# Four column tiles for the value products, plain fp32 key and value projections, and denominators gathered by TensorE

## What was changed

The value products use four column tiles of 32 instead of two of 64, each over 56 columns and not 112: 16 products per chunk, where there were 8. Keys and values are one fp32 product per half of the contraction, of the context as it was loaded (three context buffers, where there were two); the splits on ScalarE, VectorE and GpSimd are gone. The value bias is no longer added to the values: it goes once through the output projection into `bo_bc`. Saving the values and the weighed sums moves from VectorE to ScalarE, as plain copies. The denominators, which lie on the partitions next to their numerators, are brought over by three products a row (`denominators`). Queries are cleaned in four pieces and not one by one.

```diff
-TAILS = 2
+TAILS = 3
...
-            def save_output(b):
-                dve.wait_ge(pv_done, (b + 1) * TC)
-                own_blocks(o_sb[:, b % 2], o_extra[:, b] if b else None, step).then_inc(o_saved, 1)
...
+            def save_output(b):
+                act.wait_ge(pv_done, (b + 1) * TC)
+
+                after(act, aoT_ready, b - 1)
+                after(act, den_psum, b - 1)
+                nc.scalar.copy(o_sb[:, b % 2], o_psum).then_inc(o_saved, 1)
...
+            def values(v, part):
+                act.wait_ge(v_psum, v * 2 + part + 1)
+
+                after(act, pv_done, (v - 1) * TC)
+                if part == 0:
+                    copy_values(KC, V_BANK[0], v % 2, 0, 2).then_inc(v_ready, 1)
+                else:
+                    copy_values(KC + 1, V_BANK[1], v % 2, 2, 1).then_inc(v_ready, 1)
...
-                for y in range(2):
-                    for q in range(2):
-                        rows, other = (slice(GR * q + PAIR * k, GR * q + PAIR * (k + 1)) for k in (y, 1 - y))
-                        d = o_sb[other, b % 2, y]
-                        ins = nc.vector.scalar_tensor_tensor(out=rden[rows], in0=d, scalar=1e-8, in1=d, op0=ALU.mult, op1=ALU.add)
-                step(ins)
-                step(nc.vector.reciprocal(rden[:], rden[:]))
-                at = slice(b * S, (b + 1) * S)
-                step(nc.vector.tensor_tensor(aoT[:, :, at], o_sb[:, b % 2, 0], rden[:], ALU.mult))
-                for q in range(2):
-                    rows = slice(GR * q + PAIR, GR * (q + 1))
-                    nc.vector.tensor_tensor(aoT[rows, :, at], o_sb[rows, b % 2, 1], rden[rows], ALU.mult).then_inc(aoT_ready, 1)
+                step(nc.vector.scalar_tensor_tensor(out=own[:], in0=o_sb[:, b % 2, 0], scalar=side_sb[:, 0:1], in1=o_extra[:, b, 0],
+                                                    op0=ALU.mult, op1=ALU.add))
+                step(nc.vector.scalar_tensor_tensor(out=own[:], in0=o_sb[:, b % 2, 1], scalar=side_sb[:, 1:2], in1=own[:],
+                                                    op0=ALU.mult, op1=ALU.add))
+                dve.wait_ge(den_psum, b + 1)
+                nc.vector.reciprocal(rden[:], den_bank).then_inc(den_read, 1)
+                dve.wait_ge(den_read, b + 1)
+                nc.vector.tensor_tensor(aoT[:, :, b * S:(b + 1) * S], own[:].rearrange("p (j s) -> p j s", j=KH),
+                                        rden[:].rearrange("p (j s) -> p j s", j=KH), ALU.mult).then_inc(aoT_ready, 1)
...
-                terms = [(w[:, 0, k, js], c[:, k]) for k in range(KH)
-                         for w, c in ((wkv_hi, hi), (wkv_hi, lo), (wkv_lo, hi))]
-                for i, (w, c) in enumerate(terms):
-                    ins = mm(PS[:, j, 0:KP], w, c, start=(i == 0), stop=(i == len(terms) - 1))
+            def key_products(j, ctx, columns):
+                for k in range(KH):
+                    ins = mm(PS[:, j, 0:columns], wk_sb[:, k, j * 128:(j + 1) * 128], ctx[:, k, 0:columns], start=(k == 0), stop=(k == KH - 1))
...
-                for i, (x, w) in enumerate(terms):
-                    ins = mm(dst, x, w, start=(i == 0), stop=(i == len(terms) - 1))
+            def value_products(c, rows, dst, ctx):
+                for k in range(KH):
+                    ins = mm(dst, ctx[:, k, c * KC:c * KC + rows], wv_sb[:, k], start=(k == 0), stop=(k == KH - 1))
...
-                        for q in range(2):
-                            ins = mm(PS[GR * q:GR * (q + 1), O_BANK, (y * KH + j) * PR:(y * KH + j + 1) * PR],
-                                     v[0:rows, j * 2 + q, y:y + 2].rearrange("p y d -> p (y d)"), p[0:rows, q * 2 + y, j],
+                        for r in range(ROW_TILES):
+                            ins = mm(PS[r * RT:(r + 1) * RT, O_BANK, (y * KH + j) * S:(y * KH + j + 1) * S],
+                                     v[0:rows, j * ROW_TILES + r, 2 * y:2 * y + 2].rearrange("p a d -> p (a d)"),
+                                     p[0:rows, r, j, y * S:(y + 1) * S],
...
+            def swap_products(out, extra):
+
+                for y in range(2):
+                    ins = mm(den_bank, swap_sb[:, y], out[:, y], start=(y == 0), stop=(y == 1 and extra is None))
+                if extra is not None:
+                    ins = mm(den_bank, ident[:], extra[:, 1], start=False, stop=True)
+                return ins
...
+            def denominators(b):
+                pe.wait_ge(o_saved, b + 1)
+                token_bank_next(den_read, b + 1)
+                swap_products(o_sb[:, b % 2], o_extra[:, b]).then_inc(den_psum, 1)
...
             def side(u, hc):
                 v = u + 1
                 t = finished_tile(u - 2)
+                if hc == 0:
+                    if u == 1:
+                        project_bias()
+                    denominators(u - 1)
```

More of the change, by code:

```diff
@@ L347, in load_tail @@
             def load_tail(b):
-                after(sp, cT_ready, b - TAILS + 1)
+                after(sp, v_psum, 2 * (b - TAILS + 1))
                 sp.dma_start(ctx_tail[:, b % TAILS, :, 0:TAIL], tail_in[b]).then_inc(tail_loaded[b % TAILS], 16)
@@ L397, in _ @@
             loads += [((b - 3, 3 + k), 0, (load_head, b, k)) for b in range(2, B) for k in range(KH)]
-            loads += [((b - TAILS - 1, 0), 0, (load_tail, b)) for b in range(2, B)]
+            loads += [((b - TAILS, 0) if b >= TAILS else (-1, 0), 0, (load_tail, b)) for b in range(2, B)]
             for _, _, (load, *which) in sorted(loads, key=lambda x: x[:2]):
@@ L542, in exps, with copy_values @@
                 exponentials(chunk_rows(c), p_sb[:, n % 3], u, HT * TC + c).then_inc(exp_done, 1)
+            def copy_values(rows, bank, buf, c0, chunks):
+                return nc.scalar.copy(v_sb[0:rows, buf, c0:c0 + chunks, :, 0:4:3],
+                                      PS[0:rows, bank, 0:chunks * H].rearrange("p (c g y d) -> p c g y d", c=chunks, g=PAIRS, y=2))
+            def values(v, part):
[10 more added lines that the diff above has]
+                nc.scalar.copy(o_sb[:, b % 2], o_psum).then_inc(o_saved, 1)
             def tokens_turned(t):
@@ L585, in turned_saved @@
                 nc.scalar.copy(xT[:, :, cols], src).then_inc(xT_ready, 1)
[L587 to L590 removed]
             def first_side(hc):
[L593 to L594 removed]
                 if hc == 1:
                     turned_saved(2, QUERIES[1], token_columns(TT))
+                    values(0, 1)
                     sum_head(1, 0)
@@ L603, in first_side @@
                     keys(1, 1)
-                    virtual_key_hi(1)
                 if hc == 4:
+                    values(1, 0)
                     sum_head(2, 0)
@@ L608, in first_side @@
                     turned_saved(4, QUERIES[3], token_columns(TT + S))
+                    values(1, 1)
                     sum_head(2, 1)
@@ L619, in side @@
                     tokens_turned(t)
+                if hc in (3, 4) and v < B:
+                    values(v, hc - 3)
                 if hc in (3, 4) and u + 2 < B:
@@ L651, in _ @@
             exps(0)
+            values(0, 0)
             sum_head(0, 1)
@@ L656, in _ @@
                 first_side(2 * c + 1)
+            save_output(0)
             act.wait_ge(flag_ready, 1)
             branch_to_general(act, "act")
-            context_hi(2)
             for u in range(1, B):
                 for c in range(TC):
+                    if u > 1 and c == 0:
+                        save_output(u - 1)
                     if u * TC + c + 1 < B * TC:
@@ L791, in virtual_key @@
                 dve.wait_ge(tail_loaded[v % TAILS], 16 * (v // TAILS + 1))
-                dve.wait_ge(cT_ready, max(v - TAILS, min(v, TAILS - 1)) + 1)
+                if v < 2:
+                    dve.wait_ge(k_psum, 2 * (v + 1))
+                else:
+                    after(dve, v_psum, 2 * (v - TAILS + 1))
                 nc.vector.tensor_scalar(ctx_tail[:, v % TAILS, :, TAIL], head_sum[:, v], keep[:, 0:1], None, ALU.mult
                                         ).then_inc(sum_ready, 1)
[L797 to L805, removed]
-                dve.wait_ge(v_psum, v * 2 + part + 1)
-                after(dve, pv_done, (v - 1) * TC)
-                if part == 0:
-                    ins = save_values(V_BANK[0], KC, v % 2, 0, bv_bc, 2)
-                else:
-                    ins = save_values(V_BANK[1], KC + 1, v % 2, 2, bv_cnt, 1)
-                ins.then_inc(v_ready, 1)
             def queries_saved(cols, src, number):
@@ L820, in queries_saved, with queries_cleaned @@
                                         ALU.add).then_inc(q_saved, 1)
-            def queries_cleaned(b, ready, step=step):
-                cols = slice(b * S, (b + 1) * S)
-                dve.wait_ge(q_saved, QUERIES_OF[b] + 1)
-                after(dve, qT_ready, min(b, 3))
-                clean(qT[:, :, cols], q_raw[:, :, cols], clean_a, clean_m, ready, step)
+            def queries_cleaned(i, ready, step=step):
+                cols = QUERIES[i]
```

(90 more changed lines are left out.)

159 lines of the change are left out of this document (54 added, 105 removed).

## The program it belongs to

```python
# x [8,56,256], ctx [8,1500,256]; 16 heads of 16; 64 experts, 6 of them per token, F = 96
xn = layernorm(x)
q, k, v = clean(xn @ Wq.T + bq), clean(ctx @ Wk.T + bk), clean(ctx @ Wv.T + bv)
scores = clip(q @ k.T / 4, -50, 50);  scores = where(mask, scores, -50)
probs = softmax(scores); probs = probs / (probs.sum(-1) + 1e-8)
delta = clip(rs, 0, 0.3) * clean((probs @ v) @ Wo.T + bo)
x = x + layernorm(delta) * gamma + beta
# then x = x + MoE(layernorm(x)): sigmoid scores, top 4 of 8 groups, top 6 experts,
# a capacity of 48 tokens per expert, silu(gate) * up, down, and one shared expert
```

## Baseline

| | |
|---|---|
| time, median of 3 (lowest to highest) | 202.56 us (201.88 to 204.68) |
| profiled execution, its own time | 203.75 us |
| its span on the slowest core | 201.6 us |
| TensorE products busy | 151.5 us (75%) |
| VectorE busy | 138.5 us (69%) |
| ScalarE, GpSimd busy | 84.3 us, 33.3 us |
| value products L1170 | 384 records, 25.5 us |
| key and value projections L1143, L1152 | 24.1 us, 25.4 us |
| VectorE: values saved L799, 8 of each | 689 ns and 420 ns |
| VectorE: blocks picked out of PSUM L840, L842 | 442 ns, 451 ns |
| VectorE: denominators moved L856, 32 times; reciprocal L858 | 268 ns; 853 ns |
| VectorE: quotients L860 (8 times), L863 (16 times) | 276 ns, 269 ns |
| GpSimd: low part of the context L435 | 1,778 ns |
| ScalarE: high part of the context L521 | 818 ns |

### One profiled run, no edit

The page is one execution under the profiler, slowest core; times in us unless marked ns, Lnnn a source line. Parts: engine busy times, 40 slices in busy tenths (PEclk is TensorE's granted clock), DMA queues, the critical chain, the costliest instruction groups (busy, mean ns, idle before and its releaser), DMA issues.

```text
span 201.6 us, 3712 instructions; the slowest of 8 cores (195.2 to 201.6 us)
## 1 busy us (share of the span) xinstructions
PE 151.5 (75%) x1380; PEld 113.4 (56%) x1380; DVE 138.5 (69%) x433; ACT 84.3 (42%) x133; POOL 33.3 (17%) x38
## 2 busy tenths in 40 slices
PE   0578959468592979699949999994997525658992
PEld 0477858356382857476639668664855303534661
DVE  2764683349857974989975499995399899884500
ACT  2228733174216257455533745752243672241000
POOL 2524011028004021200420120222000112100000
PEclk9999979969669699999996999999799985585899
DMA  6894858999633204942893195392059996000000
GB/s 115 237 301 131 178 38 240 316 350 327 227 112 118 76 10 121 354 154 100 262 375 123 27 337 239 50 339 84 3 190 299 323 312 284 5 0 0 3 0 23
DMA packets 11015, 34.18 MB, mean 170 GB/s; under 512 B 1978, under 2 KB 5248, under 8 KB 10992
## 3 DMA queue, kind: packets, MB, share of 16 engines
q1 hardware_dynamic: 10150, 33.70, 52.6%
q10 hardware_dynamic: 842, 0.18, 0.6%
HBM read 33.82 MB, written 0.06 MB: 168 GB/s over the span
## 4 chain that ended last, share of the span: by engine, by line
DVE 26%; PE 17%; issue 10%; POOL 4%; ACT 2%; DVEq 0%; POOLq 0%
PE PS L1444 6%; PE PS L1152 3%; PE PS L1170 3%; POOL rstd L420 2%; DVE rden L856 2%; POOL room_r L435 2%; DVE rden L858 2%; DVE top_g L913 2%; DVE score L910 1%; DVE biased L911 1%; DVE v_sb L799 1%; PE PS L1260 1%; DVE room_p L831 1%; ACT room_x L513 1%; ACT room_p L533 1%
## 5 line engine op out<-in xcount | busy, mean ns | idle before, releaser
L533 ACT ACTIVATE room_p<-PS,sc_bias,sc_scale 125x896 f32<-125x896 f32 (+1 forms) x24 | 26.4, 1098 | 31.9 <-PE PS L1161 31.9
L1143 PE MATMUL PS<-room_r,room_w 128*128 128x376 f32 x96 | 24.1, 396 | 8.6 <-POOL room_r L435 5.5
L1170 PE MATMUL PS<-room_p,v_sb 125*64 125x112 f32 (+1 forms) x384 | 25.5, 278 | 2.6 <-DVE room_b L842 1.7
L1170 PEld LDWEIGHTS PS<-room_p,v_sb 125*64 125x64 f32 (+1 forms) x384 | 21.2, 148 | 9.0 <-issue 3.6
L1143 PEld LDWEIGHTS PS<-room_r,room_w 128*128 128x128 f32 x96 | 19.0, 222 | 12.5 <-POOL room_r L435 7.8
L1152 PE MATMUL PS<-room_w,room_r 128*125 128x256 f32 (+1 forms) x144 | 25.4, 331 | 0.0
L420 POOL TENSOR_TENSOR rstd<-var_eps,neg_half 112x1 f32<-112x1 f32 (+2 forms) x13 | 9.0, 689 | 98.4 <-DVE var_eps L746 98.4
L831 DVE TENSOR_SCALAR room_p<-room_p 125x896 f32<-125x896 f32 (+1 forms) x24 | 22.4, 933 | 2.4 <-ACT room_p L533 2.0
L1260 PE MATMUL PS<-w_raw,ownT 128*64 128x384 f32 x128 | 23.0, 494 | 0.0
L1152 PEld LDWEIGHTS PS<-room_w,room_r 128*125 128x125 f32 (+1 forms) x144 | 21.8, 223 | 1.9 <-issue 1.0
L513 ACT ACTIVATE room_x<-room_x 128x1125 f32<-128x1125 f32 x16 | 18.2, 1139 | 9.0 <-DMA room_x<-in_head 9.0
(11 more groups left out here) (145 smaller groups left out, 217.9 us busy)
## 6 DMA issues: line engine op xcount, KB each, us to landing
w_raw<-in_wgu SPq DMA_DIRECT2D x16, 768.0 KB, 7.9
room_x<-in_head SPq DMA_DIRECT2D x16, 562.5 KB, 4.8
w_raw<-in_wd SPq DMA_DIRECT2D x4, 768.0 KB, 7.1
room_x<-in_tail SPq DMA_DIRECT2D x8, 375.0 KB, 8.5
room_x<-in_wd SPq DMA_DIRECT2D x2, 768.0 KB, 9.5
room_p<-in_wd SPq DMA_DIRECT2D x2, 768.0 KB, 11.5
x_sb<-in_x SPq DMA_DIRECT2D x1, 448.0 KB, 9.6
room_a<-in_wq SPq DMA_DIRECT2D x1, 256.0 KB, 3.0
```

What stands on the lines that cost most here:

```text
L533: return nc.scalar.activation(p[0:rows].rearrange("p r j x -> p r (j x)"), score_banks(rows), ACT.Exp, bias=sc_bias[0:rows, b, chunk:chunk ...
L1143: ins = mm(PS[:, j, 0:KP], w, c, start=(i == 0), stop=(i == len(terms) - 1))
L1170: ins = mm(PS[GR * q:GR * (q + 1), O_BANK, (y * KH + j) * PR:(y * KH + j + 1) * PR], v[0:rows, j * 2 + q, y:y + 2].rearrange("p y d -> p ( ...
```

## Expected

The prediction took TensorE and VectorE as both nearly full in the steady rows; 202.6 us less 4 (split-context waits), 1 (end chain) and 2 (seven middle rows) was rounded to 196 us, range 189 to 203 us, 8 times in 10.

## Timing with the edit

Faster: a run takes 6.0% less time than it did.

The kernel takes 189.7 us (median of 4 runs, 188.7 to 190.12) against 202.22 us before (median of 4): a ratio of 0.940 with a 95% interval of 0.929 to 0.951, so 12.5 us or 6% faster. Medians are taken over all executions of a kernel; some executions on eight cores run some per cent longer, and the ratios and their intervals leave these out. The profiled execution took 189.81 us, its slowest core 187.7 us.

A forecast was written before the change was run, and what follows sets the result against it.

The forecast's parts named there:

- the step that weighed the gains and losses: The forecast's closing sum over the whole kernel: 202.6 - 4 - 1 - 2, rounded to 196 us.
- the seven rows after the first: The seven middle rows: TensorE's 2.2 us idle of 20 shrinks, its work grows 1 us a row; 2 us gained net.
- Which engine sets the rows: Steady rows: TensorE busy 17.8 us and VectorE 18.8 us over 20 us; whichever is relieved, the other is next.
- VectorE: Per row it loses saved values, PSUM blocks, moved denominators and quotients: 3 us of about 15.
- GpSimd: GpSimd loses 1.8 us of work; no effect of that on VectorE was forecast.
- The pace of the narrow value products: Value products, 32 records a chunk at some 33 ns: 1.05 us against 0.92 us, plus 3 us over 24 chunks.
- the slower outcome of 207 us: Narrow records at 40 ns: 1.28 us a chunk, plus 8.6 us, TensorE sets the rows; slower by over 2% had 0.11.
- Plain fp32 against three fp32r products: Projections on TensorE cost about the same: key half 1.37 against 1.30 us, values of two chunks 1.6 against 1.76 us.
- The denominators: Moving denominators by TensorE adds six records a row, about 0.6 us, 4.5 us in all.
- The start: TensorE's waits for the split context go, at the start above all: 4 us of the 5.5 gained.
- The end: The chain after the last chunk shortens by 1 us.

## Afterwards

### Why the prediction was right in direction and range, and half the size

The forecast was 196 us with a range of 189 to 203 us; the kernel takes 189.7 us where it took 202.2 us, at the lower edge of the range. The direction held. What failed is the step that weighed the gains and losses: 6.6 us were expected and 12.5 us came. That the range held the time, by 0.7 us, is owed to its width and partly to luck, as errors in the sum stood against each other: 4 us were expected at the start and 1 us at the end, where nothing came, and 2 us in the seven rows after the first, where the traces show 14.1 us.

**The main cause.** Before, TensorE stood idle for 8.0 us of the 69.0 us of rows 3 to 6, and now for none of 59.75 us. Of these 8.0 us it had waited 5.5 us for the end of VectorE's chain of a row (clip of the exponentials, weighed sums, denominators, token statistics, normalised tokens) and 1.7 us for an earlier link of it, the weighed sums. The chain lasted 9.1 us at the end of row 3 and now lasts 5.3 us. Two things had made it long: 2.0 us in which the clip was held up while GpSimd formed the low part of the context (2.61 us for a clip that takes 0.63 us), and some 2 us of moving sums and denominators on VectorE. Behind the waits TensorE's granted clock fell, too: its mean in rows 3 to 6 was 0.95 before and is 1.00 after, worth some 3.4 us (an estimate, 5% of 69.0 us). Either half of the change brought the whole gain: with the plain projections alone, which take away the subtraction, the kernel took 190.0 us; with everything but them, which shortens the rest of the chain, 188.4 us. (That second kernel also has the narrow value products; no run changed the sums and denominators alone.) And a subtraction of the old size put back on GpSimd, whose result nobody reads, took the kernel from 190.0 us to 203.4 us; 2.25 us a row put on VectorE itself took it to 207.0 us.

- *Which engine sets the rows.* The forecast had TensorE and VectorE "both nearly full" and took 0.3 us off each middle row, because TensorE's work would grow as its idle time shrank. This is the step that failed: rows 3 to 6 gave 2.3 us each. Its idle time of 2.2 us in 20 us was read as a reserve shared by many waits, while it was mostly one chain, and all of it went. Its work grew, but by less than the 1 us a row that was forecast: over the four rows 3.4 us of denominators and 3.1 us of plain projections against 4.0 us less of value products, 2.5 us in all. With the 3.4 us that the lower clock had cost, which the forecast put at nothing, this gives 8.0 + 3.4 - 2.5 = 8.9 us; 9.2 us were measured.
- *VectorE.* It was forecast to lose 3 us a row. Its busy time in rows 3 to 6 fell from 54.5 to 34.6 us, 5.0 us a row. Two terms were missing: the operations held up by GpSimd, and the cleaning of the queries, some 1.0 us in each of three of these rows before, which stands in none of them now.
- *GpSimd.* The forecast noted that GpSimd loses 1.8 us a row and gave that no effect on VectorE. The row that told was on the page: 24 clips of nearly one size at 933 ns in the mean, where single ones take 0.62 us. The Trainium skill (SBUF — State Buffer, section "SBUF: two separate sides") has VectorE and GpSimd share a pair of ports under an exclusive lock, where the other waits for a whole instruction of the one that started first. The trace agrees on the wait: the clip of 2.61 us ended 0.5 us after GpSimd's subtraction of 1.78 us. On who wins it does not bear the rule out: the record of the clip starts 0.3 us before that of the subtraction, and yet the clip was the one held up.
- *The pace of the narrow value products.* Expected: 1.05 us a chunk, slower than 0.92 us, which made them a cost of 3 us; the slower outcome of 207 us stood on 1.28 us. Measured: 0.53 us, 17 ns a record, a saving of 0.39 us a chunk and near the halving by columns that the forecast had named and set aside. The error was to take the 40 ns of the scores for an issue pace. Their weights have 125 columns, those of the new value products 32, and a weight load took 205 ns in the one and 113 ns in the other. The Trainium skill (TensorE: Matmul & The Clock Gate, section "LDWEIGHTS (loading the stationary operand)") makes the load proportional to the columns of the weights and not to their rows; these two lengths agree in direction, not in proportion. That the load sets the pace is not shown: the moving columns differ as well, 112 and 56. With two column tiles of 64 put back, in a kernel that leaves part of the weighed sums out of its output, rows 3 to 6 took 63.8 us and not 59.75 us, the kernel 193.8 us (190.5 to 194.8).
- *Plain fp32 against three fp32r products.* "About the same": a key half 1.46 us (1.37 us forecast, 1.3 us before), two chunks of values 1.73 us (1.6 us forecast). Small errors that add up: with everything changed but the split kept, TensorE was busy 56.6 us in rows 3 to 6, 3.1 us less than after. Plain projections cost TensorE that and win only by what they free elsewhere.
- *The denominators.* 0.6 us a row forecast, 0.85 us measured: six records at 140 ns and not at 100 ns. What sets their pace was not tested.
- *The start.* 4 us were expected from TensorE's waits for the split context, at the start above all. None came by the end of row 0 (37.55 us before, 37.59 us after), as none of the 5.5 us stood there: the trace before has them as 1.42 us in row 1, 3.71 us in row 2 and 0.33 us in row 4. They went, and row 1 took 4.9 us less; but row 2 took 1.2 us more, since TensorE waited 3.15 us there for the normalised tokens (1.47 us before) and its granted clock was 0.83 and not 0.91. What these waits cost by themselves no run shows; with the subtraction back on GpSimd and nobody waiting for it, some 13 us were lost again, so they cannot be the main part.
- *The end.* 1 us expected. From the last value products to the last output projection it is 2.7 us and not 4.1 us, but the whole last stretch is the same (42.4 and 42.6 us), as the first 24 records of the down products took 4.6 us at a granted clock of 0.58 and not 3.6 us at 0.76.

That the two halves do not add was seen, too: the plain projections alone, or all but them, leave TensorE a wait of 0.4 to 0.65 us at the end of row 3 where it was 2.8 us, so the second half finds nearly nothing left to take. What the narrow value products still give (4.0 us in rows 3 to 6) is spent on denominators (0.85 us a row) and on plain projections (0.8 us a row).

Not settled: whether keeping the split beside all the rest (188.4 us, ratio 0.928 to 0.937) is truly faster than the whole change (0.929 to 0.951); the intervals overlap.

### What to carry to other kernels

Before counting what a change takes off the busiest engine, follow the wait that ends that engine's gaps: here one chain of 9 us on VectorE set the rows, and either of two ways to take some 2 us out of it was worth the whole 12 us, though one of them was a change on another engine. Idle time of TensorE can cost twice, as its granted clock was lower behind the waits. Compare equal instructions with each other: here one that took four times its usual length was being held up, and a mean above the single ones was the sign of it on the page. Two changes that shorten the same chain are to be priced together, not added.

### What the runs showed of the hardware that was not expected

- An fp32 clip of 125 x 896 elements in SBUF on VectorE took 0.63 us alone and 2.59 to 2.61 us when GpSimd subtracted 128 x 752 elements (1.77 us) beside it; small operations of 0.2 us were held up as well: one of 112 x 64 elements took 1.68 us beside the unused subtraction, one of 56 x 64 took 1.79 us in the kernel before.
- Fp32 products of 32 weight columns over 56 moving columns on four column tiles follow each other at 17 ns a record (32 records in 0.53 us), of 64 columns over 112 on two tiles at 57 ns (16 in 0.92 us).
- Waits of TensorE cost more than their length: with the unused work on GpSimd TensorE's busy time grew by 5.1 us at the same work, and its mean granted clock was 0.905 and not 0.927. In the kernel before, behind a wait of 2.78 us, the granted clock was 0.52 for the 2.6 us that followed, and the value projection took 2.81 us and not 1.76 us.
